# VectorE in a graph layer's edge loop: one order for all 196 bodies, second one-hot tile behind the sum, wide products last

## The edit

VectorE has one loop of 196 bodies. In a pair the second one-hot tile stands right behind the sum (`tensor_reduce`), and the two products of 256 columns come last and signal `prod_ready`. `wts_free` is signalled by the sum, at which point the products of the pair before are done, not those of this pair; so ScalarE starts with one credit fewer. `pair` is gone.

```diff
-        def quads(eng, table, quad, between, early=None, turn=None):
+        def quads(eng, table, quad, between, done=None):
...
-                loops = [(0, BODIES, quad)] if early is None else [(0, EARLY, early), (EARLY, BODIES, quad)]
-                for first, end, one in loops:
-                    if first:
-                        turn()
-                    eng.addr_align(BLOCK, max_nops=4)
-                    with eng.Fori(first, end) as g:
-                        body(g, one)
+                eng.addr_align(BLOCK, max_nops=4)
+                with eng.Fori(0, BODIES) as g:
...
+                if done is not None:
+                    done()
...
-            act.sem_inc(wts_free, BP)
+            act.sem_inc(wts_free, BP - 1)
...
                 nc.vector.tensor_reduce(prod[:, n, :, 0, S:MID], dot[:, h].rearrange("p j c u -> p j u c"),
-                                        AX.X, ALU.add)
+                                        AX.X, ALU.add).then_inc(wts_free, 1)
+                make_hot_tile(ahead, 1, bass.ds(g * BT + (n * 2 + 3), 1))
                 for j in range(2):
                     op = nc.vector.tensor_tensor(prod[:, n, j, :, 0:S], wts[:, n, j, :, 0:S],
                                                  G[:, n, j, 0:S].unsqueeze(1).to_broadcast([P, 4, S]), ALU.mult)
-                op.then_inc(wts_free, 1)
-                make_hot_tile(ahead, 1, bass.ds(g * BT + (n * 2 + 3), 1)).then_inc(prod_ready, 1)
-
-            def pair(s, h, g, round_):
...
-                op.then_inc(g_free, 1)
-                take(dve, dot_done)
-                nc.vector.tensor_reduce(prod[:, n, :, 0, S:MID], dot[:, h].rearrange("p j c u -> p j u c"),
-                                        AX.X, ALU.add).then_inc(prod_ready, 1)
-                take(dve, prod_free)
-                make_hot((n + 1) % BP, bass.ds(g * BT + (n * 2 + 2), 2)).then_inc(wts_free, 1)
...
+                op.then_inc(prod_ready, 1)
...
-            quads(dve, 0, quad, between, spread_quad, last_rows_free)
+            quads(dve, 0, quad, between, freed)
```

More of the change, by code:

```diff
@@ L32 @@
 BP = BT // 2
-EARLY = 84
 AHEAD = 4
@@ L245, in window @@
                 return eng.snap(win, min_val=0, max_val=NB - 1)
[L247 to L254, removed]
             with eng.Fori(0, reps) as rep:
@@ L260, in quads, with fetch @@
                     eng.nop()
-                loops = [(0, BODIES, quad)] if early is None else [(0, EARLY, early), (EARLY, BODIES, quad)]
-                for first, end, one in loops:
-                    if first:
-                        turn()
-                    eng.addr_align(BLOCK, max_nops=4)
-                    with eng.Fori(first, end) as g:
-                        body(g, one)
+                eng.addr_align(BLOCK, max_nops=4)
+                with eng.Fori(0, BODIES) as g:
+                    for s in range(BQ):
+                        def fetch():
+                            eng.reg_load(words[(s + 1) % BQ],
+                                         row[0:1, bass.ds(g * BQ + (table * QUADS + s + 1), 1)])
+                        quad(s, g, eng.snap(words[s]), enter, window, fetch)
+                if done is not None:
+                    done()
         def field(eng, value, j):
@@ L750, in spread_pair, with quad @@
                                                  G[:, n, j, 0:S].unsqueeze(1).to_broadcast([P, 4, S]), ALU.mult)
-                op.then_inc(wts_free, 1)
-                make_hot_tile(ahead, 1, bass.ds(g * BT + (n * 2 + 3), 1)).then_inc(prod_ready, 1)
-            def pair(s, h, g, round_):
[L755 to L767, removed]
-                op.then_inc(g_free, 1)
-                take(dve, dot_done)
-                nc.vector.tensor_reduce(prod[:, n, :, 0, S:MID], dot[:, h].rearrange("p j c u -> p j u c"),
-                                        AX.X, ALU.add).then_inc(prod_ready, 1)
-                take(dve, prod_free)
-                make_hot((n + 1) % BP, bass.ds(g * BT + (n * 2 + 2), 2)).then_inc(wts_free, 1)
-            def quad_of(one, s, g, word, enter, window, fetch):
+                op.then_inc(prod_ready, 1)
+            def quad(s, g, word, enter, window, fetch):
                 round_ = dve.snap(g * 16 + 16).with_bounds(min_val=16, max_val=16 * BODIES)
                 for h in range(2):
-                    one(s, h, g, round_)
+                    spread_pair(s, h, g, round_)
                     if h == 0:
@@ L798, in _, with freed @@
             make_hot(0, slice(0, 2))
[L799 to L805, removed]
+            def freed():
                 dve.drain().then_inc(g_free, 1)
-            quads(dve, 0, quad, between, spread_quad, last_rows_free)
+            quads(dve, 0, quad, between, freed)
             for k in range(NB, NB + 3):
```

## The program it belongs to

```python
weight = silu(edge_length_embedded @ W_fc1) @ W_fc2        # w0, w1 (64 each), w2, w3 (32 each)
gs, gv = x1s[edge_src], x1v[edge_src]
e_s, e_v = edge_attr[:, :1], edge_attr[:, 1:]
mid0a = w0 * gs * e_s
mid0b = w3 * (einsum('euc,ec->eu', gv, e_v) / SQRT3)
mid1a = w1[:, :, None] * gs[:, :, None] * e_v[:, None, :]
mid1b = w2[:, :, None] * gv * e_s[:, :, None]
edge_feat = concatenate([mid0a, mid0b, mid1a.reshape(-1, 3 * S), mid1b.reshape(-1, 3 * V)], axis=-1)
agg = segment_sum(edge_feat, edge_dst, num_segments=n) / sqrt(NUM_NEIGHBORS)
```

## The kernel as it stood

| | |
|---|---|
| time, median of 3 runs (range) | 2202.16 us (2200.36 to 2205.4) |
| profiled execution: its own time, its span | 2213.03 us, 2211.2 us |
| PE (TensorE matmul) busy | 2134.7 us, 97% |
| DVE (VectorE) busy | 1764.7 us, 80% |
| ACT (ScalarE) busy | 1817.2 us, 82% |
| POOL (GpSimd) busy | 1595.0 us, 72% |
| first loop's pairs, L738: starts | 125.7 to 1009.9 us |
| second loop's pairs, L760: starts | 1013.0 to 2198.8 us |
| one-hot of both tiles in one, L723, mean | 417 ns |

### Profiler output for the unedited kernel

One profiled execution on the slowest core, in us unless ns is written; L12 is line 12 of the kernel. 1 busy time (PEld: TensorE's weight loads), 2 busy tenths in 40 slices (PEclk: granted clock), 3 DMA queues, 4 the chain that ended last, 5 costly groups with the idle time before them and its releaser, 6 DMA issues. The chain is left out here.

```text
span 2211.2 us, 78585 instructions
## 1 busy us (share of the span) xinstructions
PE 2134.7 (97%) x16209; PEld 1948.1 (88%) x16210; DVE 1764.7 (80%) x5847; ACT 1817.2 (82%) x6982; POOL 1595.0 (72%) x1595
## 2 busy tenths in 40 slices
PE   7989999999999999999999999999999999999998
PEld 7977788888888888888898898998999999999998
DVE  8857777777878777887788788878788888888887
ACT  5877788888888887888888888887888888888886
POOL 1057777777777777777777777777777777777775
PEclk9989999999999999999999999999999999999999
DMA  6522222222223222333333333333333333333333
GB/s 187 163 61 67 66 71 68 71 71 72 73 70 75 71 72 72 74 74 75 77 74 77 77 78 76 77 79 75 80 79 81 79 79 79 78 84 83 83 81 68
DMA packets 252615, 176.77 MB, mean 80 GB/s; under 512 B 147565, under 2 KB 223062, under 8 KB 252590
## 3 DMA queue, kind: packets, MB, share of 16 engines
q0 software_dynamic: 75792, 129.45, 22.1%
q1 hardware_dynamic: 147936, 30.87, 7.1%
q10 hardware_dynamic: 28862, 16.16, 2.5%
HBM read 160.24 MB, written 16.05 MB: 80 GB/s over the span
## 5 line engine op out<-in xcount | busy, mean ns | idle before, releaser
L407 POOL DMA_INDIRECT G<-x_table,idx x1568 | 1585.1, 1011 | 529.2 <-issue 360.4
L480 ACT ACTIVATE work<-bank_b,attr 128x96 f32<-128x96 f32 x6272 | 1514.1, 392 | 350.1 <-ACTq L222 330.2
L906 PEld LDWEIGHTS bank_c<-work 128*128 128x128 f32 x9408 | 1138.3, 191 | 136.8 <-issue 131.6
L906 PE MATMUL bank_c<-work 128*128 128x128 f32 x9408 | 1225.5, 279 | 26.7 <-PEq L222 22.9
L866 PE MATMUL bank_b<-wfc,hid 128*128 128x192 f32 x3148 | 652.6, 330 | 13.4 <-PEq L222 12.4
L866 PEld LDWEIGHTS bank_b<-wfc,hid 128*128 128x128 f32 x3148 | 496.1, 191 | 26.8 <-issue 22.2
L766 DVE TENSOR_TENSOR work<-work,G 128x256 f32<-128x256 f32 x896 | 338.8, 418 | 0.0
L760 DVE TENSOR_TENSOR dot<-G,work 128x192 f32<-128x192 f32 x448 | 159.4, 356 | 170.4 <-DVEq L222 150.3
L455 ACT ACTIVATE hid<-bank_a 128x512 f32<-128x512 f32 x394 | 277.2, 704 | 0.0
L738 DVE TENSOR_TENSOR dot<-G,work 128x192 f32<-128x192 f32 x336 | 120.3, 358 | 185.9 <-DVEq L222 171.7
L749 DVE TENSOR_TENSOR work<-work,G 128x256 f32<-128x256 f32 x672 | 253.0, 417 | 0.0
(11 more groups left out here) (90 smaller groups left out, 754.9 us busy)
## 6 DMA issues: line engine op xcount, KB each, us to landing
G<-x_table,idx POOLq DMA_INDIRECT x1568
lens<-in_len_T SPq DMA_DIRECT2D x396, 20.0 KB
xw<-in_x ACTq DMA_DIRECT2D x98, 80.0 KB
out<-outs ACTq DMA_DIRECT2D x97, 80.0 KB
xin<-in_x SPq DMA_DIRECT2D x13, 560.0 KB, 5.8
x_table<-nodes SPq DMA_DIRECT2D x13, 560.0 KB, 3.4
idx<-in_src_q SPq DMA_DIRECT2D x396, 2.0 KB
attr<-in_attr_q SPq DMA_DIRECT2D x394, 8.0 KB
```

Of the source, the lines that this page charges most:

```text
L407: pool.indirect_dma_start(out=G[:, n, j, :], out_offset=None, in_=x1, in_offset=bass.IndirectOffsetOnAxis(ap=idx[:, s, h * 2 + j:h * 2 + j ...
L480: op = nc.scalar.activation(wts[:, r, j, c, :], bank_b[h][:, col:col + MID], ACT.Copy, scale=attr[:, s, 2 * h + j, c:c + 1])
L906: return nc.tensor.matmul(to, rows[:, P * c:P * (c + 1)], onto, start=fresh and c == 0, stop=True, skip_group_check=True)
```

## Measured

The kernel now needs 5.1% more time.

The changed kernel takes 2318.13 us (median of 4 runs, 2297.8 to 2331.7) against 2203.36 us (4 runs, 2200.4 to 2205.4), a ratio of 1.0514 with a 95% interval of 1.0432 to 1.0597: 115 us slower, and its runs lie 34 us apart where those four of before lie 5 us apart. The profiled execution took 2331.72 us, its span is 2329.9 us, 118.7 us more than that of before's profiled execution, which at 2213.03 us was about 10 us above the median.

A forecast was written before the change was run, and what follows sets the result against it. The prediction took GpSimd's gathers to bound the loop, with TensorE close behind. No term shortened a gather, so the sum was near zero with a few us lost: 2203 us, range 2186 to 2222.

The forecast's parts named there:

- The gathers of GpSimd set the pace in both loops: Loop over 196 bodies: gathers busy plus idle fill 601 us of 600 in the first order, 901 of 900 in the second.
- the sum is near zero: Whole loop: no bytes, matmul or gather time change, so about zero, with a few us lost where TensorE has no slack.
- run at one pace where one loop gives way to the other: Around the switch of loops at 1013 us: 77 gathers per 100 us in both orders, TensorE 98.09% and 97.52% busy.
- The added 0.24 us of VectorE work per pair is hidden: Last 112 bodies: two 326 ns one-hots replace one of 417 ns in 448 pairs, hidden with VectorE about 80% busy.
- The strongest way to slower: Late pairs' sums on TensorE: 0.15 us in 448 pairs, 65 us at most; a third exposed gives 2224 us; slower 0.32.
- A weight buffer that comes free a pair later costs little: All bodies: ScalarE waits for weight buffers only 6.3 of 600 us, and four buffers leave room for the later release.

## Looking back

### Why the prediction failed

The main cause of the 115 us: VectorE's products with both inputs in SBUF hold up GpSimd's gathers, which pace the loop, and with a pair's two wide products (256 columns each) behind its second one-hot tile the gathers lose more time. The mean gather went from 1011 to 1088 ns, 120.8 us over 1568 gathers, against 118.7 us more span. The gathers' loss behind the wide products rose from 89 to 129 us, and behind the pair's first product, which was not moved, from 5 to 85 us. With one input of the wide products in PSUM, at the same place in the order, the kernel took 2173.9 us and a gather 964 ns, and both losses went down, to none and 14 us; with the same constant in SBUF it took 2317.1 us and a gather 1083 ns.

- *The gathers of GpSimd set the pace in both loops.* Right, and it is what made the change costly: gathers and the idle time before them still fill 602 us of a stretch of 600 and 900 us of one of 900 after it.
- *The change moves no bytes and no matmul, and none of it shortens a gather, so the sum is near zero.* This is the step that failed. The sum asked only whether the change shortens a gather, and took a gather's length as GpSimd's own. The trace of before had it otherwise: a mean gather of 999 ns from 300 to 900 us and of 1020 ns from 1200 to 2100 us, where an undisturbed one takes 0.95 us, so 50 to 70 ns in each were already lost to something, and the timeline shows the lengthened ones ending 0.82 us after a VectorE product. The term that was left out, 77 ns in 1568 gathers, is the whole result.
- *VectorE's two orders of before, one for the first 84 bodies and one for the other 112, run at one pace where one loop gives way to the other.* True (77 gathers in 100 us on both sides), but the new order is neither of the two: its wide products are a one-hot tile later than in the first. With the wide products put back ahead of that tile and nothing else changed, the kernel took 2228.4 us, 90 us less.
- *The added 0.24 us of VectorE work per pair is hidden.* VectorE's busy time rose from 1764.7 to 1794.0 us, by 29 us and not by the 105 us or so that 0.24 us in 448 pairs come to, while its share of the span fell from 80 to 77%; it did not become the limit. Where its work lies in time counted, not how much it is.
- *The strongest way to slower: the products come last and TensorE waits, 65 us at most, 2224 us.* TensorE's weight loads for the sums do stand idle longer, 216.6 against 136.8 us, but as a consequence of late gathers: with the wide products as late but one of their inputs in PSUM, it is 99.6 us. The direction was named, the mechanism was another, and the bound on its cost did not hold.
- *A weight buffer that comes free a pair later costs little.* Near right: with the wide products put back, the kernel took 2228.4 us with the buffer freed by the next pair's sum and 2219.3 us with it freed by the pair's own last product, about 9 us.

Why a shift of one tile, some 0.25 us, costs so much can be read from the timeline, though no run took it apart. VectorE starts a pair about 1.85 us after the pair's second gather has ended (605.28 to 607.13 in the changed kernel), so products and gathers keep their places toward each other: in the stretch around 605 us of the changed kernel each pair's first product falls on one gather and its wide products on the next, and pairs follow each other at 3.03 us, where two free gathers take 2 x (0.95 + 0.30) = 2.5 us. Such stretches alternate with free ones; over the whole loop pairs follow each other at 2.80 us. That the loss behind the first products falls from 85 to 14 us when only the wide ones are freed, though the first ones are unchanged, fits this. It may also be why the changed kernel's runs differ by 34 us: up to 600 us of the profiled run few gathers are held (36 of 365). That part stays a reading.

The Trainium skill, in "SBUF — State Buffer", section "Who interferes with whom", has it that a VectorE instruction with two SBUF inputs contends with a GpSimd instruction that reads SBUF, since its second input comes through the read port that the two share; the kernels whose wide products take a constant from PSUM and from SBUF (964 and 1083 ns a gather) agree. The same section of the Trainium skill lists `tensor_scalar` among the operations that can contend; the one-hot tiles are this operation, and the trace agrees in kind: 19 gathers of the changed kernel end 0.82 us behind a one-hot tile, but they lose 0.06 us each at most and 0.8 us in all.

### What to carry to other kernels

Where GpSimd's gathers pace a loop, compare their mean with their shortest, and lay their ends beside VectorE's instructions in the timeline: a constant distance shows who holds them. Then an order on VectorE is judged by what runs when a gather starts: here a change that adds 29 us to VectorE's busy time, and that VectorE has room for, cost 115 us, 5%. Moving one input of a product to PSUM frees the gathers from that product (2173.9 us here, with constants in place of the gathered scalars, so it shows what the hold costs and is no version of the kernel). And look at the products that were not moved too: most of the new loss here stands behind one of them.

### What the runs showed of the hardware

A gather takes 0.95 us when undisturbed; held up by a VectorE product of two SBUF inputs, it ends 0.82 us after that product's end. Two wide products in a row can hold it through both: gathers of 1.31 to 1.67 us occur. A product of the same length with one input in PSUM doesn't hold it (945 ns on average in 224 cases).

What began first decides. In the changed kernel all 137 gathers that started 0.045 to 0.2 us after the start of a pair's first product were held (0.98 us or more), and 42 that started up to 0.04 us after it were not (948 ns on average); there the product was longer instead, 0.41 us on average where it takes 0.36.
